# All four columns of each sixteenth group of layer 1 from the SBUF table, with ScalarE and VectorE filling five and three of eight chunks

**Trace summary.** One profiled execution on the slowest core, in us unless ns is written; L12 is line 12 of the kernel. 1 busy time (PEld: TensorE's weight loads), 2 busy tenths in 40 slices (PEclk: granted clock), 3 DMA queues, 4 the chain that ended last, 5 costly groups with the idle time before them and its releaser, 6 DMA issues. The chain is left out here.

```text
span 3962.0 us, 79185 instructions
## 1 busy us (share of the span) xinstructions
PE 2403.7 (61%) x15223; PEld 2156.1 (54%) x15223; DVE 1818.5 (46%) x8268; ACT 1586.6 (40%) x8384; POOL 2911.6 (73%) x3069
## 2 busy tenths in 40 slices
PE   6676666667766667566745555556556555555555
PEld 6665666666665666566634444444444444444444
DVE  4445444544454445454453444444444444444442
ACT  2333333333333333333334445445445544544542
POOL 4777777777777777777747777777777777777774
PEclk8788787878787878788765556556556655655656
DMA  6343343334334433444322222222222222222221
GB/s 197 104 117 104 116 131 110 106 116 129 110 109 117 125 114 109 117 123 116 109 69 59 59 59 62 61 60 59 64 59 60 64 59 59 62 62 59 59 64 42
DMA packets 192650, 354.57 MB, mean 89 GB/s; under 512 B 68462, under 2 KB 70521, under 8 KB 192200
## 3 DMA queue, kind: packets, MB, share of 16 engines
q0 software_dynamic: 97792, 200.47, 19.3%
q1 hardware_dynamic: 91866, 147.80, 11.6%
q10 hardware_dynamic: 2542, 2.39, 0.2%
HBM read 324.83 MB, written 25.60 MB: 88 GB/s over the span
## 5 line engine op out<-in xcount | busy, mean ns | idle before, releaser
L569 POOL DMA_INDIRECT both_got<-table,both_idx x3056 | 2887.0, 945 | 996.4 <-issue 903.0
L707 PE MATMUL both_window<-both_hot,both_got 128*128 128x64 f32 x3128 | 684.0, 394 | 856.8 <-issue 366.5
L707 PEld LDWEIGHTS both_window<-both_hot,both_got 128*128 128x128 f32 x3128 | 635.5, 301 | 925.7 <-issue 481.1
L644 ACT COPY both_cols_t<-table_t 128x1 f32 x6144 | 650.1, 187 | 370.4 <-issue 367.8
L726 DVE TENSOR_TENSOR both_msg<-both_ps_p,both_got 128x512 f32<-128x512 f32 x391 | 269.7, 690 | 768.9 <-DMA both_got<-table,both_idx 314.0
L677 ACT ACTIVATE both_msg<-both_msg 128x512 f32<-128x512 f32 x391 | 246.3, 630 | 866.3 <-DVE both_msg L726 866.0
L733 DVE TENSOR_TENSOR sums<-both_window,sums 128x64 f32 x782 | 175.8, 225 | 867.7 <-PE both_window L707 673.3
L707 PE MATMUL both_window<-both_hot,both_msg 128*128 128x64 f32 x3128 | 451.0, 293 | 191.1 <-issue 124.2
L707 PEld LDWEIGHTS both_window<-both_hot,both_msg 128*128 128x128 f32 x3128 | 433.7, 214 | 214.3 <-issue 139.2
L683 PE MATMUL both_ps_e<-ident,both_ea 128*128 128x128 f32 x1564 | 291.2, 316 | 354.8 <-DMA both_ea<-in_edge_attr 329.0
L690 PE MATMUL both_ps_p<-wm,both_eaT 128*128 128x128 f32 x3128 | 485.9, 307 | 0.0
(11 more groups left out here) (134 smaller groups left out, 2036.2 us busy)
## 6 DMA issues: line engine op xcount, KB each, us to landing
both_ea<-in_edge_attr SPq DMA_DIRECT2D x390, 256.0 KB
both_got<-table,both_idx POOLq DMA_INDIRECT x3056
xb<-in_x SPq DMA_DIRECT2D x24, 256.0 KB, 6.0
table<-tb SPq DMA_DIRECT2D x24, 256.0 KB, 4.0
both_xb<-in_x SPq DMA_DIRECT2D x24, 256.0 KB
x_dram<-both_x SPq DMA_DIRECT2D x24, 256.0 KB
table<-both_u SPq DMA_DIRECT2D x24, 256.0 KB
both_x<-x_dram SPq DMA_DIRECT2D x24, 256.0 KB
```

Of the source, the lines that this page charges most:

```text
L569: pool.indirect_dma_start(out=got[:, s, j, :], out_offset=None, in_=table, in_offset=bass.IndirectOffsetOnAxis(ap=idx[:, s, j:j + 1], axis ...
L644: copied = act.copy(to, row_of) if eng is act else dve.tensor_copy(to, row_of)
L707: last = pe.matmul(win_sum[k % 2], rows, hot[:, k % 4, j, :], start=(j == 0), stop=(j == J - 1))
```

**Starting point.**

- time, median of 3 runs: 3967.85 us (3966.24 to 3969.73)
- profiled execution: 3963.64 us, span 3962.0 us
- GpSimd (POOL) busy: 2911.6 us, 73%
- TensorE (PE) busy: 2403.7 us, 61%
- VectorE (DVE) busy: 1818.5 us, 46%
- ScalarE (ACT) busy: 1586.6 us, 40%
- indirect gathers, both layers: 3056, 945 ns each
- 128x1 column copies, ScalarE: 6144, 187 ns each, 650.1 us busy
- 128x1 column copies, VectorE: 3072, 154 ns each, 368.0 us busy
- first gather of layer 1: at 2058.45 us of the span

**Task.**

```python
edge_index = jnp.stack([src, dst])
x = _layernorm(x + layer0(x, edge_index, edge_attr_128, ...))
x = _layernorm(x + layer1(x, edge_index, ...))

# layer 1
h = gelu(layer_norm(node_feat, ln1_g, ln1_b))
hW = h @ W_conv
src, dst = concatenate([edge_index, loops])          # a self loop for every node
deg = segment_sum(ones, dst); dinv = rsqrt(deg)
coef = dinv[src] * dinv[dst]
agg = segment_sum(hW[src] * coef[:, None], dst)
conv_feat = node_feat + agg + b_conv
f = layer_norm(conv_feat, ln2_g, ln2_b)
f = gelu(f @ W1 + b1); f = gelu(f @ W2 + b2)
return node_feat + f
```

**Change tried.** The own group takes all of its 4 columns from `table_t`, so it issues no gather. A turn then has 64 chunks of 8 copies instead of 48, 4 to a group; of every 8 chunks 5 go to ScalarE and 3 to VectorE, where before it was 2 and 1 of every 3. `cols_t` has 2 buffers instead of 3. The transposes of a turn fall on its groups 3, 7, 11 and 15 instead of 5, 10 and 15. In `flush`, in both layers, the register read of the window's base is made by another call that leaves the bounds check out.

```diff
--- before.py
+++ after.py
@@ -52,8 +52,8 @@
 SPREAD = 12
 SLOTS = 8
 AHEAD = 6
-COLS = 3
-BUFS = 3
+COLS = 4
+BUFS = 2
 CHUNK = 8
 CHUNKS = P // CHUNK
 OWN_GROUPS = GROUPS // PACE
@@ -593,7 +593,7 @@
 
             def filler(n):
 
-                return dve if n % COLS == COLS - 1 else act
+                return dve if n % 8 in (1, 4, 6) else act
 
             def complete(k):
 
@@ -726,7 +726,9 @@
                 dve.tensor_tensor(msg[:, k % 4], ps_p[k % 2][:], got[:, s], ALU.add).then_inc(add_ok, 1)
 
             def flush(i, k):
-                first = dve.value_load(base_i[0:1, bass.ds(se.item(i, k), 1)], min_val=0, max_val=N)
+                first, = nc.values_load_multi_w_load_instructions(
+                    base_i[0:1, bass.ds(se.item(i, k), 1)], engines=[dve.engine], min_val=0, max_val=N,
+                    skip_runtime_bounds_check_because="the bases are those of nodes or N")[1]
                 dve.wait_ge(seg_ok, se.done(i, k))
                 se.reuse(dve, flushed, i, k, 1)
                 to = sums[:, bass.ds(first, WINDOW)]
```

**Estimate beforehand.** GpSimd's gathers were taken to bound layer 1: 3967.85 us less 30 us for 24 gathers of 1.25 us gave 3938 us, plus 2 us for GpSimd's waits made 3940 us, range 3933 to 3960 us.

**Effect.** Change in run time: -0.55%.

The changed kernel took 3945.9 us (median, 3943.95 to 3948.67), the kernel before 3968.79 us beside it: 22.9 us less, a ratio of 0.9945, 95% interval 0.9929 to 0.996. The profiled execution took 3948.67 us, span 3944.9 us.

What follows compares the result with a forecast made beforehand.

Steps and rivals of the forecast that it cites:

- 24 gathers of 1.25 us less on GpSimd's stream: Layer 1: one gather fewer in each of 24 turns takes 30 us off GpSimd's stream, all on the path.
- 2 us for GpSimd now and then waiting: Layer 1: 2 us added to the 3938 us sum for turns in which GpSimd waits a little.
- GpSimd's gathers set the pace: Layer 1: GpSimd issues a gather each 1.25 us, 61 in a turn of 76.4 us, with hardly any waits.
- ScalarE's and VectorE's added copies fit beside the gathers: Layer 1: 64 more copies each a turn, 10.6 us on ScalarE and 12.8 us on VectorE, stay off the path.
- the waits for the transposed column and for VectorE's statistics would shrink: ScalarE in layer 1: waits of 6.4 and 4.0 us a turn come from running ahead and shrink when it is later.
- VectorE's work costs nothing since VectorE doesn't bound: VectorE waits 25.9 us a turn for windows, so it has room; the unchecked flush read only takes work from it.
- The way to a slower kernel: Layer 1: only ScalarE's 7.5 us gather wait gives way; turns grow 3.1 us to 79.5 us, 4042 us; slower: chance 0.09.

Runs made afterwards that it cites:

- second comparison: The changed kernel unedited, run again beside the addition run and the kernel before: 3954.84 us against 3973.49 us, ratio 0.9955.

**Why the prediction was right, and where its sum was off.**

The forecast was 3940 us, from 24 gathers of 1.25 us less on GpSimd's stream and 2 us for GpSimd now and then waiting. It came out at 3945.9 us: in the range and in the forecast direction, with 22.9 us gained where 28 us were forecast. In a second comparison the gain was 18.7 us. The gain is that of the gathers taken out; what is missing of it is mainly a lengthening of other gathers by one copy of VectorE, which the prediction did not have. Its range was wide enough for that by luck.

**The main cause, GpSimd's gathers set the pace, was right.** Each gather takes 0.94 us and starts 1.25 us after the one before it. With one gather less in each of 24 turns and nothing put in its place, so that the group works on old rows there, the kernel took 3937.2 us beside 3966.3 us, 29.2 us less; 24 x 1.25 is 30 us. That is the whole worth of the change. The 2 us added for waits of GpSimd were not needed: from 2400 to 3700 us it waited 7.9 us for indices before and 7.9 us after.

**ScalarE's and VectorE's added copies fit beside the gathers: right, but for ScalarE partly by luck.** With all the copies that fill the columns and without the edit in `flush`, the kernel took 3935.8 us beside 3966.3 us, 30.5 us less, so the 64 more copies of ScalarE and 64 more of VectorE in a turn held nothing up. VectorE's wait for TensorE's windows fell from 439.9 to 223.0 us between 2400 and 3700 us, 12.8 us a turn, as much as its copies were forecast to take. ScalarE's waits for gathers fell from 127.0 to 1.9 us in that stretch. The prediction said that the waits for the transposed column and for VectorE's statistics would shrink when ScalarE runs later. They fell only from 108.7 to 99.9 us and from 67.2 to 56.0 us:

```profile
ACT both_got L668 <- PE both_own L659: 99.9, 17, 6.2
ACT both_n_sd L789 <- DVE both_n_mv L780: 56.0, 17, 3.4
```

What gave room instead was, beside the wait for gathers, ScalarE's wait for TensorE's products ahead of its gelus, 54.6 us before and about 2 us after. First the kernel before, then the changed one:

```profile
ACT both_fT L1144 <- PE both_ps_f L1136: 24.2, 51, 1.0
ACT both_fT L1144 <- PE both_own L1136: 20.7, 17, 1.5
ACT both_ps_z L1161 <- PE both_ps_z L1155: 9.7, 17, 0.6
```

```profile
ACT both_fT L1146 <- PE both_ps_f L1138: 2.1, 11, 0.4
```

That is 3.2 us a turn which the prediction did not list, and with the 7.5 us of the wait for gathers it is about the 10.6 us that the added copies were forecast to need; the 1.2 us a turn by which the other two waits fell match the shorter turn. ScalarE did not lose its lead either. Worked out from the timelines, the indices of a group were ready at least 19 us before its first gather in every turn but the first, both before and after the change.

**The step that failed: that VectorE's work costs nothing since VectorE doesn't bound.** The prediction counted only how busy VectorE was, and took the shorter register read in `flush` as free. VectorE can delay the kernel in another way: once a turn, in both layers, it copies 128x512 sums from SBUF to SBUF in 0.62 us, and a gather of GpSimd that starts while this copy runs becomes longer by the rest of the copy less 0.12 us. The changed kernel has 39 such meetings, and this holds in each of them within 0.02 us (a rest under 0.12 us costs nothing); five of them:

| rest of the copy at the gather's start, us | gather longer by, us |
|---|---|
| 0.16 | 0.04 |
| 0.33 | 0.22 |
| 0.45 | 0.33 |
| 0.51 | 0.39 |
| 0.57 | 0.45 |

In four more turns of layer 0 the copy began no more than some 0.04 us ahead of the gather; there the gather lost nothing and the copy took 0.66 to 0.70 us instead of 0.62 us. A gather under way when the copy starts loses less. Over all traces, if the copy began up to 0.2 us into the gather it lost nothing, at 0.30 us about 0.09, at 0.43 us 0.21, at 0.50 us 0.30, and from 0.52 us on nothing again. There the copy became longer in its turn, by less the later it began: 0.74 us at 0.52 us, 0.66 us at 0.60 us, 0.62 us from 0.65 us on. In most turns the copy lands near the same place of the gathers' beat, in a second execution of the changed kernel too; it follows the windows' sums, which follow the gathers. In the kernel before that place was all but harmless in layer 0 (0.12 to 0.31 us into a gather in 22 of 24 turns) and cost some 0.1 us a turn in layer 1. The change moved it to where the next gather starts. Worked out from the traces, the gathers that met a copy were longer by 3.1 us altogether before and by 13.8 us after (12.6 us in the second execution). In time order, with start and duration, in layer 1 of the changed kernel:

```profile
2949.19 0.62 DVE L1081 COPY both_aS<-sums 128x512 f32 x1 [0.20 <-issue]
2949.44 1.19 POOL L569 DMA_INDIRECT both_got<-table,both_idx  x1 [0.30 <-issue]
```

Two runs tell which edit moved it. With the unchecked register read alone, 16 gathers of layer 0 lasted over 1.1 us (one in the kernel before) and the kernel took 3969.9 us beside 3966.3 us. With the fills alone it took 3935.8 us. So in layer 0 it is the shorter read in `flush`: by the traces VectorE's copy comes 0.2 to 0.3 us earlier in the gathers' beat, and earlier was worse. In layer 1 the kernel before had 5 gathers over 1.1 us; either edit alone did not raise that (none with the read, 4 with the fills), and both together made it 19. A third run had the whole change but kept the gather. It took 3976.1 us beside 3966.3 us, 9.8 us more. GpSimd's waits for indices were 81.6 us over the span (82.5 us before), and its gathers beside the copy were longer by 10.5 us altogether, where the kernel before has 3.1 us.

VectorE's new 128x1 copies also go from SBUF to SBUF, and they are not the cause: in layer 1 of the changed kernel the 870 gathers that ran beside them and not beside the large copy took 943.6 ns on average, the others away from the large copy 944.1 ns.

The cause itself was shown by changing what that instruction is and leaving its place. Made an addition of a zero from PSUM, it lasted 1.06 us instead of 0.62 us, lay over the starts of the gathers as before, and stretched none (the longest of those gathers took 0.953 us). The kernel then took 3943.0 us beside 3954.8 us for the changed kernel and 3973.5 us for the kernel before, so 11.9 us came back, and the whole gain was 30.5 us. The edit changed the operation and the place of one operand together; which of the two frees the gathers was not run.

The Trainium skill, in "SBUF — State Buffer", section "Who interferes with whom", says that a copy on VectorE in a two-port mode and GpSimd share one pair of ports, that whoever comes first holds it for its whole instruction, and that the other waits. Where the copy came first the trace agrees: a gather waits out the copy but for 0.12 us. Where the gather came first it doesn't: a copy that began 0.12 to 0.20 us into a gather of 0.944 us took 0.62 us as ever, and the gather was no longer, so this gather does not hold the pair for its whole time. That the copy was in a two-port mode is not shown; its time, 1.2 ns for each of 512 elements, doesn't tell. The same section says that an instruction of VectorE with at most one input in SBUF, outside those modes, doesn't contend with GpSimd, and the run with the addition agrees (longest gather 0.96 us in layer 0 from 100 us on).

**The sum, closed.** In the profiled spans, 3962.0 us became 3944.9 us. 24 gathers at 1.25 us are -30.0 us; longer gathers are +7.4 us in layer 0 and +3.7 us in layer 1; the end behind the last gather is +1.7 us, which no run explains and which the second profile of the changed kernel shows as +1.1; the start and the stretch between the layers cancel. That makes -17.2 us, against the 17.1 us measured. The times of the profiled executions differ by 15.0 us: what a time has beyond its span was 1.6 us before and 3.8 us after. It was 1.6 to 2.7 us in the other executions of the kernel before and 3.0 to 4.9 us in all kernels with the added fills, and its cause stays open. The medians differ more, by 22.9 us, because the profiled execution of the kernel before was 5.1 us below its median and that of the changed kernel 2.8 us above. Why the gain was 18.7 us in the second comparison is not shown in full. Its changed kernel was 8.9 us slower than that of the first, with a median gather of 947 ns instead of 944 ns (9.1 us over 3032 gathers); its kernel before was 4.7 us slower, and of that no trace was kept.

**The other side.** The way to a slower kernel was that ScalarE's waits for the column and for the statistics don't shrink, that ScalarE becomes the limit and that each turn grows to 79.5 us. Those waits did shrink little, by 20.0 of 175.9 us in the stretch, but the wait ahead of the gelus made up for it. A turn took 76.3 us before and 75.2 us after.

**What to carry to other kernels.**

When one engine's queue is full from end to end, an instruction removed from it is worth its whole beat, and work added to the others is free as long as each still falls behind by less than its lead. But look at more than the busy shares of the others: a single SBUF-to-SBUF copy of VectorE can lengthen GpSimd's gathers, and whether it does depends on where it lands in their beat, to a tenth of a microsecond. If the minimum, the median and the maximum of a group of equal instructions part after an edit, look up what stands beside the longest. Where VectorE has the time, here 0.44 us more for each, making such a copy an addition with an operand in PSUM is surer than tuning its place.

**What the runs showed of the hardware.**

- A gather of 128 rows issued by GpSimd (0.944 us) was lengthened by VectorE's SBUF-to-SBUF copy of 128x512 f32 (0.62 us) in two ways: by the rest of the copy less 0.12 us if it started during the copy, and by up to 0.30 us if the copy started 0.21 to 0.50 us into it. The copy reads with a stride of 4 elements and takes about 1.2 ns an element. Where the gather was lengthened the copy's own row still shows 0.61 to 0.63 us; where the copy started 0.52 to 0.60 us into a gather it was the copy that grew, to 0.74 us at most, and the gather did not.
- VectorE's SBUF-to-SBUF copies of 128x1 f32 (0.154 us) lengthened no gather: 870 gathers beside them took 943.6 ns on average.
- VectorE's addition of 128x512 with one operand in SBUF and one spread from PSUM took 1.06 us and lengthened no gather, though it lay over their starts.
- Taking the bounds check of one register read out of VectorE's stream in each group cost 5.1 us in layer 0, by the place of one copy alone (1951.7 to 1956.8 us from first to last gather).
